# Second norm, gate, ranks, dispatch and shared experts of a 9,088-token block, arranged as one pipeline over groups of four token tiles

### Which function is being tuned?

```python
h = h + attn(layernorm(h))
x = layernorm(h).reshape(-1, 128)
probs = softmax(x @ gate_w.T)                 # 16 experts
top_v, top_i = top_k(probs, 4)
top_v = softmax(top_v)
combine = einsum('tk,tke->te', top_v, one_hot(top_i, 16))
for e in range(16):                           # hidden width 512
    routed += combine[:, e:e+1] * (gelu(x @ re_w1[e] + re_b1[e]) @ re_w2[e] + re_b2[e])
for j in range(2):
    shared += gelu(x @ se_w1[j] + se_b1[j]) @ se_w2[j] + se_b2[j]
h = h + routed + shared / 2
```

### What does the change do?

Everything from the second norm to the shared experts becomes one pipeline over 18 groups of four tiles (the last has three that hold tokens). For a group, TensorE turns the tiles to token rows, VectorE takes mean and variance there and iterates the inverse root, ScalarE writes the normalised rows four times, straight into one of three send buffers, and TensorE turns them back for the gate and the shared experts. The gate, the top four and the slots are computed for the group; counts of earlier groups are carried in `next_slot`. Each expert now owns a fixed stretch of 71 x 128 rows in `slot_rows`, so a row's slot is known without the counts of later groups. `slot_rows` grows from 38,912 filled rows to 149,504. At the end `lists()` works out, for each of the 304 listed tiles, its expert and its first slot, and SyncE reads that slot from a register for each load of the routed stage. The pipeline is written out for all groups where the loop of before was a hardware loop. The attention, the routed experts and the final sum are otherwise as before.

```diff
 STEPS = 6
 SLOT_TILES = -(-(TOKENS * TOPK // 128 + EXPERTS) // STEPS) * STEPS
-FILL_TILES = SLOT_TILES + 4
-FILLS = 16
-SLOTS = FILL_TILES * 128
+LISTED = SLOT_TILES + 4
+EXPERT_ROWS = TILES * 128
+FILLS = 73
+SLOTS = FILLS * 2048
 ASSIGNED = PADDED * TOPK
 ROW = D + 2
 MASKED = -1e30
@@ -594,8 +595,9 @@
         cls_done = sem("cls_done")
-        slot_rows = nc.dram_tensor("slot_rows", (SLOTS + 128 * TOPK, ROW), F32, kind="Internal").ap()
-        FT = FILL_TILES // FILLS
+        slot_rows = nc.dram_tensor("slot_rows", (SLOTS, ROW), F32, kind="Internal").ap()
+        FT = 2048 // 128
+        assert SLOTS // 128 >= EXPERTS * TILES + LISTED - TOKENS * TOPK // 128
         fill = region[:, 0:FT * ROW].rearrange("p (j c) -> p j c", c=ROW)
         fill_ready, fill_out = sem("fill_ready"), sem("fill_out")
         SPARE = 128 * FT
...
         norm1 = Norm(0)
...
+        GT = 4
+        GROUPS = DISPATCHED // GT
+        GTOK = GT * 128
...
+            nc.gpsimd.iota(row_of.bitcast(I32), pattern=[[128 * TOPK, DISPATCHED], [1, TOPK]], base=0,
+                           channel_multiplier=TOPK).then_inc(tables_ready, 1)
...
+            nc.gpsimd.iota(first_slot, pattern=[[EXPERT_ROWS, EXPERTS]], base=0, channel_multiplier=0,
+                           allow_small_or_imprecise_dtypes=True).then_inc(tables_ready, 1)
+            nc.gpsimd.iota(next_slot, pattern=[[EXPERT_ROWS, EXPERTS]], base=0, channel_multiplier=0,
+                           allow_small_or_imprecise_dtypes=True).then_inc(tables_ready, 1)
+            nc.gpsimd.iota(tile_iota, pattern=[[1, LISTED]], base=0, channel_multiplier=0,
+                           allow_small_or_imprecise_dtypes=True).then_inc(tables_ready, 1)
...
+        def front_pe(pe):
+            def turn(g):
+                if g == 0:
+                    pe.wait_ge(maxt_done, SETS * (IMAGES + 1))
+                    pe.wait_ge(resid, IMAGES + 1)
+                else:
+                    pe.wait_ge(normed, GT * g)
+                for j in range(GT):
+                    t = g * GT + j
+                    last = nc.tensor.transpose(bank[6][:, j * 128:(j + 1) * 128], hT[:, t * 128:(t + 1) * 128], ident[:, :])
+                last.then_inc(fr_turned, 1)
...
+                pe.wait_ge(normed, GT * g + GT)
...
+                for j in range(GT):
+                    last = nc.tensor.transpose(bank[7][:, j * 128:(j + 1) * 128], send[g % SENDS][:, j, 0, 0:D], ident[:, :])
+                last.then_inc(xg_mm, 1)
+            def gate(g):
+                pe.wait_ge(xg_ev, g + 1)
...
+                for j in range(GT):
+                    last = nc.tensor.matmul(bank[5][:, j * EXPERTS:(j + 1) * EXPERTS], xg[g % 2][:, j * 128:(j + 1) * 128],
+                                            gate_wT[:, :], start=True, stop=True)
+                last.then_inc(gate_mm, 1)
+            def ranks(g):
+                if g == 0:
...
+                pe.wait_ge(chosen_ready, g + 1)
+                n = tiles_in(g)
+                for d in range(n):
+                    nc.tensor.matmul(bank[5][:, GE + d * EXPERTS:GE + n * EXPERTS], ones_b if d else before,
+                                     chosen[:, 0:(n - d) * EXPERTS], start=(d == 0), stop=(d == n - 1))
+                for j in range(n):
+                    last = nc.tensor.matmul(bank[5][:, 2 * GE:2 * GE + EXPERTS], ones_b, chosen[:, j * EXPERTS:(j + 1) * EXPERTS],
+                                            start=(j == 0), stop=(j == n - 1))
+                last.then_inc(rank_mm, 1)
...
+                    nc.tensor.matmul(bank[k][:, 0:PASS], w1_blocks(expert_w[:, e, :], k), xg[g % 2][:, v * PASS:(v + 1) * PASS],
+                                     start=True, stop=True).then_inc(sh_mm, 1)
+            def output(g, v):
+                p = g * 2 + v
+                if p:
...
+                for e in range(SHARED):
+                    for k in range(FB):
+                        pe.wait_ge(sh_act, (p * SHARED + e) * FB + k + 1)
+                        last = nc.tensor.matmul(bank[4][:, 0:PASS], w2_blocks(expert_w[:, e, :], k), act_s[e][:, k, :],
+                                                start=(e == 0 and k == 0), stop=(e == SHARED - 1 and k == FB - 1))
+                    last.then_inc(sh_out, 1)
+            turn(0)
+            turn_back(0)
+            gate(0)
+            pe.wait_ge(early_w, EARLY_W)
+            for g in range(GROUPS):
+                more = g + 1 < GROUPS
+                if more:
+                    turn(g + 1)
+                hidden(g, 0, 0)
+                hidden(g, 0, 1)
+                ranks(g)
+                output(g, 0)
+                if more:
+                    turn_back(g + 1)
+                hidden(g, 1, 0)
+                if more:
+                    gate(g + 1)
+                hidden(g, 1, 1)
+                output(g, 1)
+        def front_act(act):
+            def normalise(g):
+                q = g % SENDS
+                if g == 0:
+                    act.wait_ge(tables_ready, 1)
+                if g >= SENDS:
+                    act.wait_ge(sent[q], sent_before(g))
+                act.wait_ge(scaled, g + 1)
+                for j in range(GT):
+                    nc.scalar.activation(send[q][:, j, :, 0:D], bank[6][:, j * 128:(j + 1) * 128].unsqueeze(1).to_broadcast([128, TOPK, D]),
+                                         ACT.Identity, scale=rstd[g % 2][:, j:j + 1], bias=shift[g % 2][:, j:j + 1]).then_inc(normed, 1)
+            def exps(g):
+                act.wait_ge(gate_x, 2 * g + 1)
+                nc.scalar.activation(logits, logits, ACT.Exp).then_inc(gate_e, 1)
+                act.wait_ge(gate_x, 2 * g + 2)
+                nc.scalar.activation(top_e, top_e, ACT.Exp).then_inc(gate_e, 1)
+            def gelus(g, v):
+                for e in range(SHARED):
+                    for k in range(FB):
+                        p = g * 2 + v
+                        act.wait_ge(sh_mm, (p * SHARED + e) * FB + k + 1)
+                        if k == 0 and p:
+                            act.wait_ge(sh_out, (p - 1) * SHARED + e + 1)
+                        nc.scalar.activation(act_s[e][:, k, :], bank[k][:, 0:PASS], ACT.Gelu,
+                                             bias=b1T[:, (EXPERTS + e) * FB + k:(EXPERTS + e) * FB + k + 1]).then_inc(sh_act, 1)
+            normalise(0)
+            exps(0)
+            for g in range(GROUPS):
+                gelus(g, 0)
+                if g + 1 < GROUPS:
+                    normalise(g + 1)
+                gelus(g, 1)
+                if g + 1 < GROUPS:
+                    exps(g + 1)
...
+            def scales(g):
+                dve.wait_ge(fr_turned, g + 1)
+                for j in range(GT):
+                    n[0] += 1
+                    nc.vector.bn_stats(stats6[:, j, :], bank[6][:, j * 128:(j + 1) * 128]).then_inc(front_v, 1)
+                dve.wait_ge(front_v, n[0])
+                for j in range(GT):
+                    n[0] += 1
+                    nc.vector.bn_aggr(meanvar[:, j, :], stats6[:, j, :]).then_inc(front_v, 1)
+                dve.wait_ge(front_v, n[0])
+                y = rstd[g % 2]
+                link(nc.vector.tensor_scalar(var_e, meanvar[:, :, 1], LN_EPS, None, ALU.add))
+                link(nc.vector.tensor_scalar(half_y.bitcast(I32), var_e.bitcast(I32), 1, None, ALU.arith_shift_right))
+                link(nc.vector.tensor_scalar(y.bitcast(I32), half_y.bitcast(I32), -1, RSQRT_SEED, ALU.mult, ALU.add))
+                for _ in range(4):
+                    link(nc.vector.scalar_tensor_tensor(half_y, y, -0.5, y, ALU.mult, ALU.mult))
+                    link(nc.vector.tensor_tensor(half_y, half_y, var_e, ALU.mult))
+                    link(nc.vector.scalar_tensor_tensor(y, half_y, 1.5, y, ALU.add, ALU.mult))
+                nc.vector.scalar_tensor_tensor(shift[g % 2], meanvar[:, :, 0], -1.0, y, ALU.mult, ALU.mult).then_inc(scaled, 1)
+            def ends(g):
+                if g == 0:
+                    dve.wait_ge(tables_ready, FRONT_TABLES)
+                if g >= SENDS:
+                    dve.wait_ge(sent[g % SENDS], sent_before(g))
+                nc.vector.tensor_copy(send[g % SENDS][:, :, :, D], row_of[:, g * GT:(g + 1) * GT, :]).then_inc(ends_in, 1)
+            def take_x(g):
+                dve.wait_ge(xg_mm, g + 1)
+                if g >= 2:
+                    dve.wait_ge(sh_mm, (g - 1) * 2 * HIDDENS)
+                nc.vector.tensor_copy(xg[g % 2], bank[7][:, :]).then_inc(xg_ev, 1)
+            bc = [128, GT, EXPERTS]
+            bck = [128, GT, TOPK, EXPERTS]
+            def gate_in(g):
+                dve.wait_ge(gate_mm, g + 1)
+                got = bank[5][:, 0:GE].rearrange("p (t e) -> p t e", e=EXPERTS)
+                link(nc.vector.tensor_reduce(row1, got, AX.X, ALU.max))
+                nc.vector.tensor_tensor(logits, got, row1.unsqueeze(2).to_broadcast(bc), ALU.subtract).then_inc(gate_x, 1)
+            def gate_top(g):
```

(185 more changed lines are left out.)

189 lines of the change are left out of this document (37 added, 152 removed).

### What does the profiler show before the change?

The page is one execution under the profiler, slowest core; times in us unless marked ns, Lnnn a source line. Parts: engine busy times, 40 slices in busy tenths (PEclk is TensorE's granted clock), DMA queues, the critical chain, the costliest instruction groups (busy, mean ns, idle before and its releaser), DMA issues.

```text
span 2353.7 us, 68375 instructions
## 1 busy us (share of the span) xinstructions
PE 2009.6 (85%) x19382; PEld 1725.6 (73%) x19383; DVE 1367.3 (58%) x5737; ACT 1321.7 (56%) x4691; POOL 1472.3 (63%) x2265
## 2 busy tenths in 40 slices
PE   3888989999999999999990687777699999999985
PEld 3777767777677677767780566666699999999985
DVE  6777347777776777777229322222466666666655
ACT  1555348877877787778400444544355555555541
POOL 6777447677677677776500577777665655656554
PEclk7999999999999999999755789999899999999999
DMA  7899770000000000000100111111122222222249
GB/s 162 174 178 177 233 278 1 0 0 0 0 0 0 0 0 0 0 0 0 45 1 0 35 52 51 52 52 51 53 68 67 69 67 68 68 67 69 68 127 314
DMA packets 151387, 155.90 MB, mean 66 GB/s; under 512 B 27552, under 2 KB 127708, under 8 KB 149020
## 3 DMA queue, kind: packets, MB, share of 16 engines
q1 hardware_dynamic: 132278, 116.57, 19.5%
q0 software_dynamic: 19072, 38.87, 5.2%
HBM read 91.62 MB, written 63.74 MB: 66 GB/s over the span
## 4 chain that ended last, share of the span: by engine, by line
DVE 26%; PE 24%; issue 21%; POOL 13%; DMA 6%; DVEq 6%; ACT 3%; SPq 1%; POOLq 0%; ACTq 0%
POOL slot_rows L1440 9%; DVE work L1076 5%; PE bank L1494 5%; PE bank L1513 4%; DVEq L1533 4%; ACT work L1004 3%; DVE region L1090 3%; DVE region L1076 3%; PE bank L575 3%; PE bank L799 2%; DVE xT L1541 2%; PE bank L876 2%; DMA xT<-routed_rows 2%; DVE xT L1538 2%; POOL work L531 2%
## 5 line engine op out<-in xcount | busy, mean ns | idle before, releaser
L1571 POOL DMA_INDIRECT routed_rows<-xT x300 | 347.6, 1159 | 246.5 <-DVE xT L1558 155.3
L1523 ACT ACTIVATE xT<-bank,xT 128x128 f32<-128x128 f32 x1200 | 343.2, 369 | 260.9 <-PE bank L1494 260.9
L1440 POOL DMA_INDIRECT slot_rows<-work x288 | 280.1, 973 | 203.6 <-DVE work L1425 124.1
L1534 DVE COPY xT<-region 128x1028 f32 x302 | 213.8, 708 | 215.6 <-issue 200.7
L1494 PE MATMUL bank<-xT 128*128 128x128 f32 x2408 | 333.4, 282 | 0.0
L1513 PE MATMUL bank<-xT 128*128 128x128 f32 x2400 | 317.6, 275 | 0.0
L1494 PEld LDWEIGHTS bank<-xT 128*128 128x128 f32 x2408 | 293.4, 192 | 9.8 <-DVE xT L1541 0.2
L1513 PEld LDWEIGHTS bank<-xT 128*128 128x128 f32 x2400 | 292.8, 192 | 0.0
L953 POOL TENSOR_SCALAR work<-work 128x128 f32<-128x128 f32 x528 | 186.6, 383 | 113.2 <-DVE work L1082 113.2
L953 POOL TENSOR_SCALAR region<-region,work 128x128 f32<-128x128 f32 x512 | 180.9, 383 | 119.5 <-DVE work L1082 119.5
L1015 ACT ACTIVATE work<-work 128x128 f32<-128x128 f32 x528 | 204.4, 389 | 15.5 <-DVE work L1076 14.0
(11 more groups left out here) (253 smaller groups left out, 4397.2 us busy)
## 6 DMA issues: line engine op xcount, KB each, us to landing
region<-in_x_dram SPq DMA_DIRECT2D x192, 196.0 KB
slot_rows<-region SPq DMA_DIRECT2D x16, 1235.0 KB, 21.0
xT<-slot_rows SPq DMA_DIRECT2D x302, 65.0 KB, 1.8
xT<-routed_rows SPq DMA_DIRECT2D x17, 1024.0 KB, 7.7
region<-in_L_ffn_re_w_dram SPq DMA_DIRECT2D x32, 256.0 KB, 5.4
routed_rows<-xT POOLq DMA_INDIRECT x300, 2.7
slot_rows<-work POOLq DMA_INDIRECT x288, 2.3
out_dram<-xT SPq DMA_DIRECT2D x17, 256.0 KB, 5.2
```

What stands on the lines that cost most here:

```text
L1440: nc.gpsimd.indirect_dma_start(slot_rows, bass.IndirectOffsetOnAxis(ap=send_to[a][:, k:k + 1], axis=0), send[a][:, k, :], None).then_inc(s ...
L1523: nc.scalar.activation(act_r[u % 2][:, k, :], bank[2 + u % 2][:, k * 128:(k + 1) * 128], ACT.Gelu, bias=tile_w[u % 3][:, 2 * HIDDEN + k:2 ...
L1534: nc.vector.tensor_copy(tile_w[c % 3].unsqueeze(1), expert_w[:, bass.ds(e, 1), :]).then_inc(w_ready, 1)
L1571: nc.gpsimd.indirect_dma_start(routed_rows, bass.IndirectOffsetOnAxis(ap=y_to[u], axis=0), y_row[u], None).then_inc(y_sent[u], 16)
```

### How fast was the old version?

| | before |
|---|---|
| median of 3 runs | 2352.85 us (2349.88 to 2364.41) |
| profiled execution, its own time | 2355.47 us |
| its span | 2353.7 us |
| mean granted TensorE clock | 0.938 |
| busy share PE / DVE / ACT / POOL | 85% / 58% / 56% / 63% |
| chain that ended last, by engine | DVE 26%, PE 24%, issue 21%, POOL 13%, DMA 6%, DVEq 6% |

### What was predicted before the run?

A group's chain of engine handovers, 22.5 us against GpSimd's 20, was taken to set the pace: 26 + 17 x 22.5 = 408 us, then lists 22 and 9 behind, a 439 us stretch instead of 551; 2241 us, range 2200 to 2288.

### What happened to the run time?

Run time went down by 4.7%.

| | before | after |
|---|---|---|
| median | 2358.63 us (2349.88 to 2372.72, 4 runs) | 2252.47 us (2245.96 to 2260.1, 4 runs) |
| ratio after / before | | 0.9532, 95% interval 0.9488 to 0.9576 |
| span of the profiled execution | 2353.7 us | 2246.9 us |

The account below looks back on a forecast made before the run.

Parts of the forecast that it names:

- the stretch: From the second norm's first matmul to the first routed matmul: forecast to fall from 551 us to 439, 112 us off.
- First send 26 us into the stretch: Pipeline start: GpSimd's first send of group 0 was estimated 26 us after the second norm begins, against 176 us before.
- A period of 22.5 us: Each pipeline group was to take 22.5 us, a little slower than the 20 us GpSimd alone would allow.
- The terms of the chain: One group: weights and scales 6 us, normalising 2.5, turning back 1, hidden and output matmuls 3.6 each, adding to exponentials 2.5.
- the GELU table load of 1.3 us: In each group's chain, loading ScalarE's GELU table was counted in series at 1.3 us.
- the 2 us for signals: In each group's chain, signals between engines were counted at 2 us.
- One period for all groups: Pipeline: the same 22.5 us was used 17 times, putting the last group's slots at 408 us.
- Lists 22 us, with 9 us behind them: Pipeline end: `lists()` runs 47 linked operations, about 22 us; last output, add and first loads follow, 9 us.
- The larger fill costs nothing: Under the attention, whose DMA queues are idle: filling 78 MB instead of 20 was given no time.
- The loads by register have slack: Routed stage: loads whose slot is read from a register were said to have six tiles of slack.

### Why was the prediction right?

The main cause of the gain is that the sends no longer wait for the norm, the gate and the slots of all tokens. Before, GpSimd sent nothing for the first 175.8 us of the stretch from the second norm to the routed experts; after, for 23.9 us. That is 151.9 us. The new pipeline is a little slower than the old loop once it runs (389.2 us from first to last send instead of 369.9), and the end of it 12.9 us longer, so the stretch went from 551.0 to 431.4 us. No run undid the overlap by itself; its share is read from the two traces, whose parts add up.

- **First send 26 us into the stretch.** It was 23.9.
- **A period of 22.5 us, set by a chain over VectorE, ScalarE and TensorE just above GpSimd's 20 us.** The mean was 22.2, and the last group's slots were there after 396.8 us instead of the 408 forecast. Which side sets the pace was tested three times. With all sends held back by 20 us the stretch got no longer (425.0 us). With one shared expert instead of two it fell to 400.6 us, and GpSimd's waits for slots from 31.9 to 4.4 us. With nine VectorE operations on 128x4 numbers fewer in each group (one step of the inverse root instead of four) the kernel took 2217.13 us against 2252.47, and the short periods fell by 1.7 us. So the chain sets the pace, and it leads through VectorE's inverse root.
- **The terms of the chain.** They were right in the main. In a short group at full clock, from 1344.8 to 1365.7 us of the trace after, weights and scales took 7.5 us (6 forecast), normalising 2.8 (2.5), turning back and the hidden matmuls 4.9 (4.6), the output matmuls 3.6 (3.6), the add, the top four and the exponentials 2.0 (2.5): 20.8 us. What the sum of 22.5 had too much is the GELU table load of 1.3 us, which lies beside VectorE's work (at 1345.05 us) and not in the chain, and most of the 2 us for signals.
- **One period for all groups.** Not so. The prediction took matmul times at full clock throughout; the trace after has groups of 20.7 us at a granted clock of 1.00 (2.4 GHz) and of 24.2 us at 0.86, in which part of the matmuls runs at the lower level: a row of eight hidden matmuls reads 3.60 us instead of 1.97. That mean and forecast agree so well is luck: the long groups are 1.7 us longer than reckoned and the short ones 1.8 us shorter. With nine VectorE operations fewer, TensorE's wait before turning back fell from 2.7 to 2.9 us to 0.8 to 1.2, its other regular wait stayed at 1.6, and the granted clock stayed at 1.00; one period of 17 was long, against seven or eight in the four profiles with the full chain and both experts. With one shared expert, where TensorE idles longer, the granted clock was 0.61 to 0.83. That the waits decide on the clock is the likely reading; no run changed the waits alone at equal work. The Trainium skill, "TensorE: Matmul & The Clock Gate", section "HAM oscillation — how this bites in real kernels", tells of a kernel whose clock falls again and again because the engine idles between bursts. The rows here show the same pattern, but with shorter waits than those in its example, 2.7 to 2.9 us.
- **Lists 22 us, with 9 us behind them.** They took 26.3 and 8.3 us (1549.4 to 1575.7 to 1584.1). The lists, not the last sends, hold back the routed stage: worked out behind the last outputs, they began 9.6 us later and the stretch got 5.4 us longer, though the last send started 20.8 us before the lists' last operation. The operations were linked one behind the other as reckoned; the comparison takes 0.41 us from start to start, the addition 0.51 and the multiply-add 0.57, 1.49 us for each expert.
- **The larger fill costs nothing.** This was the step that failed, by 8.7 us in this trace. Its traffic was reckoned as harmless because the attention moves no data by DMA. But while all 16 DMA engines were busy, TensorE stood still for 3.0 and 5.3 us in the attention's second image with nothing to wait for in the trace, and that image took 21.6 us instead of 12.0. The kernel before with only the larger fill shows the same image (22.8 us) and a ratio of 1.0035 (1.0004 to 1.0066). With the fill held back until eight images were done (issued from 459 us instead of 272) the changed kernel's attention took 782.1 us, as before the change, instead of 790.7. In the other four profiles whose larger fill starts ahead of the attention the same image takes 19.7 to 21.8 us. The ten instruction packets that the DMA queues carry between 300 and 400 us lie in saturated time in the changed kernel and in the kernel before with the larger fill, and with the fill held back in a time of empty data queues, so a late instruction fetch is the reading that fits. It was not measured by itself.
- **Where the other microseconds are.** The attention's first image ended 5.6 us later than before. Of this, 4.8 us were there when the fill was first issued (272.5 us against 267.7), ahead of which nothing differs, so they aren't the change's. Over the eight profiles of this study the first image ends between 353.5 and 371.7 us, the latest of them with no fill ahead of it. Whether the fill adds to this time is open: in the kernel before with only the larger fill it ended 8.9 us later, with the first block issued at the same time (267.8 us).
- **The loads by register have slack.** Right: what lies behind the stretch took 662.9 us against 665.5.

In the sum, the stretch was forecast at 439 us and took 431.4, 8 us better; it started 15.5 us later, which the prediction didn't have, and what lies behind it took 2.6 us less. So the spans differ by 106.8 us instead of the 112 forecast, and the medians by 106.2. The median after is 11 us above the 2241 us forecast; the other half of that is the median before, 2358.63 us beside the result and 2352.85 when the forecast was made.

### What carries over to other kernels?

If a stage needs totals only to place its results, give each receiver a fixed stretch of the largest size and work out the packed list afterwards: the passes before it can then run as one pipeline. Price such a pipeline by its handovers as well as by its busiest engine. Here the busiest engines had gaps, a chain of 16 tiny linked operations stood between two matmul groups, and leaving out nine of them gave 35 us. And preparing a larger buffer is not free only because the data queues are idle. Here the long transfer did no harm once the attention's loop was running, so that is a place to try first.

### What did the runs show of the hardware?

- A DMA stream at 420 GB/s held up TensorE by 1.0 to 3.0 and by 5.3 to 5.6 us at two places of the second image, which is straight code ahead of the attention's loop, in each of six profiles; the same stream over the running loop (40 blocks between 470 and 570 us) held up nothing.
- The granted clock fell below 1.00 now and again in a pipeline whose TensorE is busy 79% of a short group (16.40 of 20.80 us): with waits of 2.7 to 2.9 and 1.6 us in each period, seven or eight of 17 periods were long, with waits of 0.8 to 1.2 and 1.6 us one of 17.
- An indirect send of 128 rows keeps GpSimd busy for 0.97 us and is followed by a gap of 0.30 us, in both kernels. Under the lists' run of 304-column VectorE operations it takes 1.19 us instead; with one step of the inverse root, where the sends go on behind the lists, it was back at 0.97 us there.
